# Four-layer transformer stack on one core: another order in the second layer, the third-to-fourth layer passage by halves

## The edit

In the second layer, TensorE computes the Hadamard product after it has turned the second half, and ScalarE copies it there; the value product of the second half comes ahead of its gate rows, and the last output rows ahead of the third layer's first projections. VectorE computes `first_key(0)` in the middle of the second half's residual, and does the second half's `mixed_values` and `wkv` ahead of `residuals(1, 0)`. ScalarE does all four gates of the second layer before it copies turned tiles. The last expert, the dense projection, the residual and the turning between third and fourth layer go by halves; ScalarE copies projected tiles ahead of turned ones and between the roundings of weights. The turns of q and k come in pairs at four places, and the exponential for lambda moves behind the gated products.

```diff
--- before.py
+++ after.py
@@ -305,6 +305,7 @@
         DIAGONAL3 = [n for n, (g, h, k) in enumerate(UNITS3) if k == 2 * h]
         GROUPS3 = [[u for u, v in enumerate(UNITS3) if v[0:2] == (m // 2, m % 2)] for m in range(16)]
         LAG3 = 2
+        TURNS3 = {6: (0, 1), 8: (2, 3), 10: (4, 5), 12: (6, 7)}
 
         def blocks_of(u):
 
@@ -405,8 +406,8 @@
 
         SPLIT = [True, True, True, True]
 
-        QKV_BANK = [None, None, (0, 2), (4, 0, 2)]
-        QKV_TURNED = [None, None, (0, 1), (0, 1, 3)]
+        QKV_BANK = [None, None, (0, 2), (4, 0, 6)]
+        QKV_TURNED = [None, None, (0, 1), (0, 1, 1)]
         TURNED_BANK = [(0, 1, 2, 3), (2, 3, 6, 7), (2, 3, 4, 5), (0, 1, 2, 3)]
         S_BANK = [None, (0, 1, 6, 7), (0, 1, 2, 3), (4, 5, 6, 7)]
         XLO = [xlo, xlo, xlo, xlo3]
@@ -1010,9 +1011,9 @@
                 shared_hidden(1, f)
             shared_rows(1)
 
-            def token_major(lhs, w, first_bank, ready):
-
-                for t in range(NT):
+            def token_major(lhs, w, first_bank, ready, tiles=range(NT)):
+
+                for t in tiles:
                     for c in range(DC):
                         mm = pe.matmul(bank[first_bank + t // 2][:, (t % 2) * D:(t % 2 + 1) * D], lhs[:, c, t * P:(t + 1) * P],
                                        w[:, c, :], start=(c == 0), stop=(c == DC - 1))
@@ -1058,32 +1059,36 @@
                                        w_rwkv[:, 3, c, :], start=(c == 0), stop=(c == DC - 1))
                     mm.then_inc(s_ready, 1)
 
-                turn_xn(1, range(ST))
-                if layers > 2:
+                def hadamard():
 
                     pe.wait_ge(wff3_in, 16)
+                    pe.wait_ge(kr_done, 2)
                     for i in range(4):
                         if i >= 2:
                             pe.wait_ge(had_copied, i - 1)
                         pe.matmul(bank[i % 2][:, :], con[:, C_HAD:C_HAD + P], w_down3[:, 2 * i:2 * i + 2, :].rearrange("p f d -> p (f d)"),
                                   start=True, stop=True).then_inc(had_ready, 1)
-                    pe.wait_ge(had_copied, 4)
+
+                turn_xn(1, range(ST))
                 pe.wait_ge(fold_split, 7)
                 turned(1, 1)
                 rwkv_product(0, 0, (0, 1))
                 rwkv_product(2, 0, (4, 5))
                 rwkv_product(1, 0, (2, 3))
                 turn_xn(1, range(ST, NT))
+                if layers > 2:
+                    hadamard()
+                    pe.wait_ge(had_copied, 4)
                 turned(1, 3)
                 pe.wait_ge(kr_done, 2)
                 rwkv_product(0, 1, (0, 1))
                 pe.wait_ge(kr_done, 4)
                 rwkv_product(2, 1, (4, 5))
+                rwkv_product(1, 1, (6, 7))
                 pe.wait_ge(v1_done, 1)
                 pe.wait_ge(fold_split, 9)
                 for t in range(ST):
                     lin_rows(t, 2 + t // 2)
-                rwkv_product(1, 1, (6, 7))
                 pe.wait_ge(kr_done, 6)
                 pe.wait_ge(rwkv_done, 1)
                 for t in range(ST):
@@ -1091,13 +1096,13 @@
                 pe.wait_ge(kr_done, 8)
                 for t in range(ST, NT):
                     lin_rows(t, 2 + t // 2)
+                pe.wait_ge(rwkv_done, 2)
+                for t in range(ST, NT):
+                    out_rows(t)
                 if layers > 2:
                     turn_xn(2, range(ST))
                     pe.wait_ge(wq_split, 1)
                     qkv_rows(w_qkv2, w_qkv2_hi, 2, range(ST))
-                pe.wait_ge(rwkv_done, 2)
-                for t in range(ST, NT):
-                    out_rows(t)
             if layers > 2:
 
                 turn_xn(2, range(ST, NT))
@@ -1115,10 +1120,10 @@
                                              [m[:, c, b * S:(b + 1) * S] for m in (xnT, xlo)], c == 0, c == DC - 1)
                             mm.then_inc(rdy, 1)
 
-                def down(e, q):
+                def down(e, q, tiles=range(NT)):
                     pe.wait_ge(gu_split, GU0 + 4 * e + 4)
                     pe.wait_ge(down_split, e + 1)
-                    for t in range(NT):
+                    for t in tiles:
                         if t % 2 == 0:
                             pe.wait_ge(e2_done, 8 * e + t + 2)
                         for f in range(DC):
@@ -1141,14 +1146,21 @@
                         mm = pe.transpose(bank[t // 2][:, (t % 2) * 256 + c * P:(t % 2) * 256 + (c + 1) * P],
                                           ctx_tok[:, t, c * P:(c + 1) * P], ident)
                     mm.then_inc(ctxT_ready, 1)
-                down(E2 - 1, 1)
-                pe.wait_ge(ctxT_done, 4)
-                token_major(ctxT, w_dense, 0, s_ready)
+                for b in range(B):
+                    tiles = range(ST * b, ST * b + ST)
+                    down(E2 - 1, 1, tiles)
+                    if b == 0:
+                        pe.wait_ge(ctxT_done, 4)
+                    token_major(ctxT, w_dense, 0, s_ready, tiles)
             if layers > 3:
 
-                turn_xn(3)
+                turn_xn(3, range(ST))
                 pe.wait_ge(wq_split, 2)
-                qkv_rows(w_qkv3, w_qkv3_hi, 3)
+                qkv_rows(w_qkv3, w_qkv3_hi, 3, range(2))
+                pe.wait_ge(e2_done, E20 + 8 * E2)
+                qkv_rows(w_qkv3, w_qkv3_hi, 3, range(2, 3))
+                turn_xn(3, range(ST, NT))
+                qkv_rows(w_qkv3, w_qkv3_hi, 3, range(3, NT))
                 pe.wait_ge(qkv_done, 4 * NT)
 
                 def turn_qk(t):
@@ -1172,10 +1184,9 @@
                             mm = product(pe, bank[2 * i + n % 2][:, :], [m[:, c, f * P:(f + 1) * P] for m in w],
                                          [m[:, c, b * S:(b + 1) * S] for m in (xnT, xlo3)], c == 0, c == DC - 1)
                         mm.then_inc(rdy, 1)
-                    if n >= 6 and n % 2 == 0 and (n - 6) // 2 < 5:
-                        turn_qk((n - 6) // 2)
-                for t in range(5, NT):
-                    turn_qk(t)
+                    if n in TURNS3:
+                        for t in TURNS3[n]:
+                            turn_qk(t)
                 pe.wait_ge(qT_done, NT)
                 pe.wait_ge(kz_done, 2 * NT)
                 pe.wait_ge(silu3_done, 2 * NF)
@@ -1592,11 +1603,13 @@
 
             golden_parts = [golden_zone, lambda: golden_pick(0), lambda: golden_pick(1), golden_weights]
 
-            def residuals(layer, b):
+            def residuals(layer, b, between=None):
 
                 dve.wait_ge(s_done, NT // 2)
                 residual(layer, 2 * b)
                 statistics(layer + 1, 2 * b)
+                if between:
+                    between()
                 residual(layer, 2 * b + 1)
                 statistics(layer + 1, 2 * b + 1)
                 normalised(layer + 1, 2 * b)
@@ -1612,7 +1625,8 @@
             rests(1, 0)
             shared_sum(2)
             shared_sum(3)
-            residuals(0, 1)
+            if layers < 2:
+                residuals(0, 1)
 
             if layers > 1:
 
@@ -1649,14 +1663,14 @@
                     dve.wait_ge(kr_done, 4 * b + 4)
                     dve.tensor_tensor(rr[b], rr[b], vv[b], ALU.mult).then_inc(rwkv_done, 1)
 
-                first_key(0)
+                residuals(0, 1, lambda: first_key(0))
+                rests(1, 1)
                 mixed_values(0)
-                rests(1, 1)
+                first_key(1)
                 wkv(0)
-                first_key(1)
-                residuals(1, 0)
                 mixed_values(1)
                 wkv(1)
+                residuals(1, 0)
                 rests(2, 0)
                 residuals(1, 1)
                 rests(2, 1)
@@ -1697,8 +1711,8 @@
                     dve.wait_ge(gu_rounded, 4 * e + n + 1)
                     dve.tensor_tensor(r(v), bank[2 + n % 2][:, :], rounded(h), ALU.subtract).then_inc(gu_split, 1)
 
-                def add_expert(e, q, last=False):
-                    for t in range(NT):
+                def add_expert(e, q, last=False, tiles=range(NT)):
+                    for t in tiles:
                         dve.wait_ge(e2_ready, 8 * e + 2 * (t // 2) + 2)
                         w = gw[:, t, e:e + 1] if isinstance(e, int) else gw[:, t, bass.ds(e, 1)]
                         dve.scalar_tensor_tensor(g_tok[:, t, :], bank[4 + t // 2][:, (t % 2) * D:(t % 2 + 1) * D], w,
@@ -1746,8 +1760,13 @@
                     dve.wait_ge(ctxT_ready, 2 * i + 2)
                     dve.tensor_copy(ctxT[:, :, i * 256:(i + 1) * 256].rearrange("p c (t n) -> p t c n", t=2),
                                     bank[i][:, :].rearrange("p (t c n) -> p t c n", t=2, c=DC)).then_inc(ctxT_done, 1)
-                add_expert(E2 - 1, 1, last=True)
-                between(2)
+                add_expert(E2 - 1, 1, last=True, tiles=range(ST))
+                residuals(2, 0)
+                if layers > 3:
```

(59 more changed lines are left out.)

## What the kernel has to compute

```python
x = L0_attn_x
xn = _layernorm(x, axis=-1)
s = _L0_attn_ref(xn, ...)      # 16 heads of 128, softmax
g = _silu(_L0_ffn_ref(xn, ...)) # 8 routed experts, top 2, and a shared one
x = x + s * g
xn = _layernorm(x, axis=-1)
s = _L1_attn_ref(xn, ...)      # RWKV step, below
g = _silu(_L1_ffn_ref(xn, ...)) # einsum('bsi,oi->bso', x, weight * scale) + bias
x = x + s * g
xn = _layernorm(x, axis=-1)
s = _L2_attn_ref(xn, ...)      # qkv, rotary, 16 heads of 16, over the batch axis, dense
g = _silu(_L2_ffn_ref(xn, ...)) # 8 gated experts, all computed, weighted sum
x = x + s * g
xn = _layernorm(x, axis=-1)
s = _L3_attn_ref(xn, ...)      # differential attention, RMS-normed q and k, 1 - lambda_full * second
g = _silu(_L3_ffn_ref(xn, ...)) # silu(x W1) * (x W3), Hadamard transform, W2
x = x + s * g

def _L1_attn_ref(x, ...):
    xk = x * time_mix_k + (1.0 - time_mix_k) * xx   # xv, xr alike
    k = jnp.einsum('btc,oc->bto', xk, w_key)
    v = jnp.einsum('btc,oc->bto', xv, w_value)
    r = jax.nn.sigmoid(jnp.einsum('btc,oc->bto', xr, w_rec))
    ww = time_first + k
    qq = jnp.maximum(pp_p, ww)
    e1 = jnp.exp(pp_p - qq)
    e2 = jnp.exp(ww - qq)
    wkv = (e1 * aa_p + e2 * v) / (e1 * bb_p + e2)
    return jnp.einsum('btc,oc->bto', r * wkv, w_out)
```

## Baseline

| what | value |
|---|---|
| time, median of 3 runs | 940.62 us (939.65 to 942.65) |
| the profiled execution's own time | 942.85 us |
| its span | 941.1 us |
| TensorE (PE) busy | 884.3 us, 94% |
| VectorE (DVE) busy | 588.9 us, 63% |
| ScalarE (ACT) busy | 441.5 us, 47% |
| GpSimd (POOL) busy | 444.2 us, 47% |
| chain of work that ended last | PE 86%, DVE 8%, ACT 3%, issue 2% |

### One profiled run, no edit

One profiled execution on the slowest core, in us unless ns is written; L12 is line 12 of the kernel. 1 busy time (PEld: TensorE's weight loads), 2 busy tenths in 40 slices (PEclk: granted clock), 3 DMA queues, 4 the chain that ended last, 5 costly groups with the idle time before them and its releaser, 6 DMA issues.

```text
span 941.1 us, 15587 instructions
## 1 busy us (share of the span) xinstructions
PE 884.3 (94%) x5496; PEld 739.0 (79%) x5496; DVE 588.9 (63%) x1210; ACT 441.5 (47%) x890; POOL 444.2 (47%) x299
## 2 busy tenths in 40 slices
PE   5999999999999999999999886899999979989998
PEld 4888888888688899999979675678788957856677
DVE  6799898988850264465485744576676674336632
ACT  3666666666621354555343452533343344246610
POOL 5567676766408266466570110059634245026610
PEclk9999999999999999999999988899999989979999
DMA  8101101010043365454031220011120100000001
GB/s 306 34 18 33 33 17 33 17 33 17 0 168 144 114 209 192 153 182 133 29 87 48 105 86 0 1 45 46 33 56 22 56 1 1 1 1 2 3 1 45
DMA packets 22143, 59.02 MB, mean 63 GB/s; under 512 B 2897, under 2 KB 13393, under 8 KB 19025
## 3 DMA queue, kind: packets, MB, share of 16 engines
q1 hardware_dynamic: 20560, 54.20, 17.3%
q0 software_dynamic: 1536, 4.20, 1.4%
HBM read 50.00 MB, written 8.39 MB: 62 GB/s over the span
## 4 chain that ended last, share of the span: by engine, by line
PE 86%; DVE 8%; ACT 3%; issue 2%; POOL 1%; DMA 1%; POOLq 0%; SPq 0%; DVEq 0%; ACTq 0%
PE banks L101 22%; PE banks L102 21%; PE banks L103 21%; PE banks L903 6%; PE banks L1205 3%; PE banks L1233 3%; PE banks L1192 2%; DVE stats L1269 1%; PE banks L1017 1%; DVE banks L1689 1%; DVE x L1264 1%; DVE xn L1280 1%; PE banks L855 1%; DVE arenaC_rounded L1698 1%; PE banks L856 1%
## 5 line engine op out<-in xcount | busy, mean ns | idle before, releaser
L1854 ACT ACTIVATE banks<-banks,small 128x512 f32<-128x512 f32 x128 | 84.9, 663 | 79.7 <-DVE small L1329 79.7
L1329 DVE TENSOR_REDUCE small<-banks 128x1 f32<-128x512 f32 x128 | 86.8, 678 | 10.5 <-PE banks L103 10.5
L101 PE MATMUL banks<-xnT_rounded,arenaD_rounded 128*128 128x512 f32 x224 | 90.2, 403 | 2.9 <-POOL arenaC_rounded L659 1.5
L102 PE MATMUL banks<-s_tok_rounded,arenaD_rounded 128*128 128x512 f32 x224 | 90.6, 404 | 0.0
L103 PE MATMUL banks<-arenaC_rounded,arenaD_rounded 128*128 128x512 f32 (+1 forms) x256 | 89.5, 350 | 0.0
L103 PE MATMUL banks<-xnT_rounded,arenaC_rounded 128*128 128x512 f32 x192 | 77.4, 403 | 0.0
L103 PE MATMUL banks<-xnT_rounded,arenaD_rounded 128*128 128x512 f32 x192 | 75.9, 395 | 0.0
L101 PE MATMUL banks<-arenaC_rounded 128*128 128x512 f32 (+1 forms) x192 | 71.2, 371 | 1.6 <-DVE arenaC_rounded L1458 1.6
L1344 DVE SCALAR_TENSOR_TENSOR arenaC<-banks,small,arenaC 128x512 f32<-128x512 f32 x96 | 71.1, 741 | 0.0
L102 PE MATMUL banks<-arenaD_rounded,arenaC_rounded 128*128 128x512 f32 (+1 forms) x192 | 68.6, 357 | 0.0
L903 PE MATMUL banks<-arenaC,arenaB 128*128 128x256 f32 x256 | 56.6, 381 | 1.5 <-DVE arenaB L1352 0.8
(11 more groups left out here) (389 smaller groups left out, 2577.8 us busy)
## 6 DMA issues: line engine op xcount, KB each, us to landing
arenaD<-in_wexp SPq DMA_DIRECT2D x8, 1060.0 KB, 6.1
arenaD<-in_wexp SPq DMA_DIRECT2D x8, 1024.0 KB, 5.0
arenaC<-in_wqkv SPq DMA_DIRECT2D x16, 384.0 KB, 3.1
arenaD<-in_wexp SPq DMA_DIRECT2D x8, 512.0 KB, 3.6
slots<-arenaB SPq DMA_DIRECT2D x1, 2560.0 KB, 10.0
arenaB<-in_sw SPq DMA_DIRECT2D x1, 2084.0 KB, 7.5
arenaC<-in_wo SPq DMA_DIRECT2D x1, 2048.0 KB, 14.5
arenaC<-slots SPq DMA_DIRECT2D x8, 256.0 KB, 2.8
```

The costliest lines, as they stand in the source:

```text
L101: pe.matmul(o, r(lhs[0]), r(rhs[0]), start=start, stop=False)
L102: pe.matmul(o, r(lhs[0]), r(rhs[1]), start=False, stop=False)
L1329: dve.tensor_reduce(negmax[:, n % 4:n % 4 + 1], bank[3 + n % 4][:, :], AX.X, ALU.max, negate=True).then_inc(max_done, 1)
L1854: act.activation(prob[r], prob[r], ACT.Exp, bias=negmax[:, r:r + 1], accum_out=rowsum[:, r:r + 1]).then_inc(exp_done, 1)
```

## Timing with the edit

Change in run time: -3.0%.

The changed kernel takes 914.04 us, median of four runs (907.81 to 915.88), the kernel before 941.56 us beside it (four runs): ratio 0.970, 95% interval 0.9645 to 0.9751, so 27.5 us faster (differences of the medians). The profiled execution of the changed kernel took 915.85 us, with a span of 914.0 us against 941.1.

A forecast was written before the change was run, and what follows sets the result against it. The prediction took TensorE to bound the kernel (884.3 us busy of 941.1). It summed 15 us (second layer) + 6.5 (third to fourth layer) + 1 (end of the gated layer) = 22.5 us saved, forecasting 918 us, range 911 to 927.

The forecast's parts named there:

- The second layer, forecast 15 us: Second layer: work moved into TensorE's gaps saves 17 us, less 2 for waits on banks and copies.
- the slow restarts: Second layer: after a wait TensorE's matmuls take 0.43 us instead of 0.24, about 2 us lost at each of three restarts.
- The deduction: Second layer: 2 us taken off the summed 17 us for waits on banks and copies.
- the last output rows at 1.74 us: Second layer's end: output rows (1.74 us at 582.13) go before the next projections, whose first matmul moves from 571.97 to near 563.
- The Hadamard product, forecast as what fills the first gap: Second layer: moving its 3.53 us starts the first half 2.5 us earlier, the second about 3 us, clock returning 2 more.
- The passage from third to fourth layer, forecast 6.5 us: Between third and fourth layer: working by halves starts the next projection near 757 instead of 763.72, saving 6.5 us.
- The turns in pairs and the late exponential, forecast 1 us: End of the gated layer: keys in pairs and the exponential table loaded earlier take off about 1 us.
- The strongest way to the other side: New in-order waits hold up ScalarE and VectorE as much as gaps shrink: 944 us; same 0.02, slower 0.02.

## Looking back

### Why the direction was right and some steps of the sum were not

**The main cause.** The kernel is 27.5 us faster because at its hand-overs TensorE no longer stands still, and then restarts at about half the clock, while VectorE and ScalarE do, in list order, work that is not needed next. A hand-over is a fixed sequence: normalise a half of the tokens, turn its tiles, copy them out (ScalarE), subtract for the low-order half (VectorE), and only then multiply. Most of the gain lies in the second layer, where three gaps of about 5 us each became pauses of 0.7 to 1.5 us. With that layer's part alone the kernel took 924.8 us against 945.2 us beside it, a ratio of 0.979 where the whole change has 0.970. From the first turned tiles of the second layer to the copy of the third quarter turned for the third layer, the trace shows 49.4 us instead of 66.6. Putting back groups of orders there opens the gaps again:

- Put back were, on VectorE, `first_key(0)` behind the whole residual, `mixed_values(0)` ahead of the second half's low-order tiles and `first_key(1)` behind `wkv(0)`, and on ScalarE the receptance ahead of the copies of the turned tiles. With the Hadamard product in front in both kernels, the stretch grew by 6.2 us and the kernel took 921.1 us instead of 914.4. TensorE waited 5.3 us and then ran at a clock of 0.50. ScalarE was the last link: it copied the turned tiles 3.6 us later, behind exponentials that had waited for the first key, and behind the receptance. The single orders were not told apart.
- With the last output rows put back behind the third layer's first projections, and `mixed_values(1)` and `wkv(1)` back behind the first residual, the stretch grew by 12.8 us and the kernel took 927.3 us. A further 2.4 us came behind it, with a restart at a clock of 0.50. Here VectorE was the last link: it subtracted for the low-order half only after `wkv(1)`, and then stood idle 12.9 us until the output rows came.

The two add up to 19.0 us in the stretch, a little over the 17.3 us that the whole gained there: these two groups account for the gain, and each by itself takes a little of the other's. The earlier value product and the order of the gates were not undone, so their share is not known. In the changed kernel VectorE finishes `wkv(1)` before the residual's first product is to be had, so it costs nothing. VectorE's timeline after:

```profile
553.55 1.23 DVE L1664 TENSOR_TENSOR arenaB<-arenaB 128x1024 f32<-128x1024 f32 x1
556.17 0.69 DVE L1274 TENSOR_TENSOR g_tok<-g_tok,banks 128x512 f32<-128x512 f32 x1 [1.39 <-PE banks L1058]
```

L1664 is the last operation of `wkv(1)`, L1274 the first of the residual. Between them VectorE even waited 1.39 us for the output rows.

**The second layer, forecast 15 us, measured 19.0.** The prediction found the three gaps and the slow restarts behind them, summed 17 us and took 2 off for waits on banks and copies. Measured were 17.3 us in the stretch and 1.7 us behind it. The 1.7 us go with the third restart, now at full clock, and were seen with the second layer's part alone: 241.2 us to the first scores instead of 242.9. The deduction is half of the error in size: the pauses left are 0.7 to 1.7 us each, and the clock stays at 1.00 around them. The other half is in the sum itself. It wanted the third layer's first projections 9 us earlier, at 563 instead of 572, which leaves 8 us behind them. They came at 566.4, which is 7.9 us earlier once the profiled execution's later arrival (2.4 us, in code that did not change) is taken off; from there to the fifth tile's projections 9.3 us more were gained, and 1.7 us behind. One reading goes some way to account for this: the prediction put the last output rows at 1.74 us, but that row held only the last eight of their matmuls. In TensorE's timeline before there are sixteen:

```profile
581.97 3.62 PE L1057 MATMUL banks<-arenaB 128*128 128x256 f32 x16
```

So moving them ahead of the projections delayed these by 3.6 us and shortened the passage behind by as much.

**The Hadamard product, forecast as what fills the first gap.** This step failed. The prediction wanted the first half 2.5 us earlier with the product out of its way, and the second half earlier still because the product, 3.5 us of TensorE's work, would fill the wait ahead of it. The first part came true: from the turned copy to the first product 2.1 us instead of 4.6. But with the product put back in front, and all else as changed, the kernel took 914.4 us, the ratio to before 0.968 against 0.970, and the second half's products started 15.6 us behind that copy, against 15.8 in the changed kernel and 19.3 before. The other orders alone had closed the gap: 1.6 us of waiting were left there, so the product put into it costs 2.6 us there, about what it frees ahead of the first half (2.5), where a wait of 1.7 us opens when it leaves. Whether it would have helped with the old orders, in a gap of 5.3 us, was not run.

**The passage from third to fourth layer, forecast 6.5 us, measured 6.5.** The changed kernel needs 232.9 us from the third quarter's copy to the fourth layer's first scores, the kernel with the second layer's part alone 241.2. Of these 8.3 us, 1.8 belong to the turns, as the kernel with q and k turned one at a time shows (234.7 us). As forecast, VectorE did the first half's residual while TensorE was still at the second half, of the last expert's product and then of the dense projection, and the projections started 1.9 us behind its end instead of 9.6. That the saving matches to the tenth is luck. From the third quarter's copy to the first projection the gain is 7.7 us against the kernel with the second layer's part alone (163.8 instead of 171.6). About 1 us of it goes back at once: TensorE now turns the second half's tiles between projections, and from the first projection to the first gated product it took 19.6 us instead of 18.6.

**The turns in pairs and the late exponential, forecast 1 us, measured about 4.** With q and k turned one at a time and three turns left for the end, but the late exponential kept, the kernel took 918.2 us against 914.0 and 914.4 for two kernels with pairs. The prediction counted a short tail of waits. It left out that the scores wait for eight masked copies of the keys on VectorE, and what the pause does to the clock. VectorE before, at the end of the gated layer:

```profile
829.88 0.69 DVE L1790 TENSOR_TENSOR arenaB<-banks,arenaC 128x512 f32<-128x512 f32 x1 [2.54 <-PE banks L103]
830.48 0.48 DVE L1776 TENSOR_SCALAR s_tok<-banks,con 128x256 f32<-128x256 f32 x1
...
833.22 0.48 DVE L1776 TENSOR_SCALAR arenaB<-banks,con 128x256 f32<-128x256 f32 x1
```

and after:

```profile
808.07 0.69 DVE L1805 TENSOR_TENSOR arenaB<-banks,arenaC 128x512 f32<-128x512 f32 x1 [2.10 <-PE banks L103]
```

The copies end at 833.70 and the first scores start at 833.80, and with single turns in the changed kernel the same 0.1 us lies between them (809.27 and 809.37); the code has TensorE wait for these copies. The profile had put TensorE's 2.7 us of waiting there down to "issue", which names no releaser. With pairs VectorE has only the last product left, and TensorE waits 0.9 us. The clock of the attention behind it goes with the pause: 0.50 to 0.54 in its first 6 us in the three kernels with single turns, 0.69 to 1.00 in the five with pairs. From the first scores to the end this is 107.0 to 107.3 us against 103.5 to 106.1; between the kernel with single turns and the changed one it is 1.9 us. The exponential for lambda brought nothing at this pause by its place: single turns with it late had the same 2.7 us as before. What its leaving does for ScalarE between third and fourth layer was not run by itself.

**The sum.** 19.0 + 6.5 + about 4, less the 2.4 us by which this profiled execution came later into the second layer, gives the 27.1 us between the two spans. The forecast of 918 us erred by 4 us, on the cautious side: it was short by 4 in the second layer and 3 at the turns, and the later arrival hid 2.4 of these. So the total was nearer than its terms, by chance; the attention at the end alone varied by 2.6 us between kernels that have the same code there.

**The strongest way to the other side**, new in-order waits that hold up ScalarE and VectorE, did not come about. With the second layer's part alone the time behind it, up to the fourth layer's first scores, was 241.2 us instead of 242.9, so none of its gain was given back there.

### What to carry to other kernels

Where a busy engine waits at a hand-over, look at what the engines on the way do between two steps of that hand-over, and move out of it all that nobody waits for next. Here reordered lists on VectorE and ScalarE, with TensorE's output rows moved to match, gave the 17.3 us of the second layer, and the one filler that was tried gave nothing. Before filler work is credited, ask whether the wait that it should fill is still there after the other moves, and what wait opens where the filler stood. Add to each closed pause what the clock behind it returns. When the length of a step is read from a chain of work, check in the timeline that the row holds all of the step. Where a wait is put down to "issue", look for the last operation that ended just before it did.

### What the runs showed of the hardware

Ahead of the first scores with single turns, TensorE did 1.5 us of turns and then paused for 2.65 us. The granted clock was 0.95 in the 6 us up to the first scores, 0.50 in the 6 us from them, and 0.91 in the next 20; before the change it was 1.00, 0.54 and 0.89. 0.50 is the lower of its two levels, 1.2 GHz. Pauses of 0.7 to 1.7 us inside the product stages left it at 1.00, the level of 2.4 GHz. With two waits of 0.9 us next to each other at the first scores it was 0.69, 0.81, 0.85, 1.00 and 1.00 in five kernels with the same order there, so the clock behind such short waits varies where the order is the same, and with it the time to the end (103.5 us at 1.00, 104.9 to 106.1 us below).

The Trainium skill, in "TensorE: Matmul & The Clock Gate", Part 1, says that the throttled state is the default and that activity releases it, and gives 426.7 ns from start to start for matmuls of 512 columns at the lower level. The trace of the kernel before agrees with this figure: behind its first gap the steps are 0.43 us. There the clock fell to 0.60 in the gap (540 to 544 us) and was back at 1.00 from 548 us.

```profile
544.15 0.63 PE L102 MATMUL banks<-s_tok_rounded,arenaC_rounded 128*128 128x512 f32 x1
544.58 0.63 PE L103 MATMUL banks<-xnT_rounded,arenaB_rounded 128*128 128x512 f32 x1
```
